# A decoder of two layers on eight cores: another order in the mixing and feed-forward stage, the up matrix made on POOL, and the last butterfly level taken into the rotation

**Trace summary.** The page is one execution under the profiler, slowest core; times in us unless marked ns, Lnnn a source line. Parts: engine busy times, 40 slices in busy tenths (PEclk is TensorE's granted clock), DMA queues, the critical chain, the costliest instruction groups (busy, mean ns, idle before and its releaser), DMA issues.

```text
span 161.9 us, 2595 instructions; the slowest of 8 cores (158.1 to 161.9 us)
## 1 busy us (share of the span) xinstructions
PE 124.5 (77%) x1002; PEld 77.8 (48%) x1002; DVE 92.0 (57%) x240; ACT 66.5 (41%) x109; POOL 52.0 (32%) x96
## 2 busy tenths in 40 slices
PE   6996898982719365667285999997986998999980
PEld 2563364552518121666263788576434553344560
DVE  0039994629557976869965201853369871167442
ACT  3112959896850423202335222144015666503310
POOL 6084777922169037780003400000085000020001
PEclk9999999997555978559968569999999999999998
DMA  4999999980000000000000000000000000000000
GB/s 116 220 316 316 317 325 315 307 296 16 0 4 0 4 0 0 0 0 0 0 0 0 4 0 0 2 4 0 4 0 0 0 4 0 0 0 4 0 0 32
DMA packets 2972, 10.54 MB, mean 65 GB/s; under 512 B 592, under 2 KB 1168, under 8 KB 2320
## 3 DMA queue, kind: packets, MB, share of 16 engines
q1 hardware_dynamic: 2816, 9.85, 19.6%
q10 hardware_dynamic: 144, 0.52, 1.1%
HBM read 10.24 MB, written 0.13 MB: 64 GB/s over the span
## 4 chain that ended last, share of the span: by engine, by line
PE 52%; DVE 23%; ACT 8%; issue 6%; POOL 5%; DMA 3%; POOLq 0%; DVEq 0%; ACTq 0%
PE PS L1557 4%; PE PS L435 4%; POOL STEPS L747 4%; PE PS L189 3%; DMA FRONT<-in_xq 3%; PE PS L1387 3%; PE PS L448 3%; PE PS L402 2%; PE PS L1061 2%; PE PS L1572 2%; PE PS L591 2%; DVE TDT L977 2%; PE PS L1377 2%; PE PS L468 2%; PE PS L1067 2%
## 5 line engine op out<-in xcount | busy, mean ns | idle before, releaser
L638 ACT ACTIVATE STEPS<-PS,FRONT 128x1024 f32<-128x1024 f32 x12 | 12.7, 1120 | 4.2 <-PE PS L435 4.2
L747 POOL TENSOR_TENSOR STEPS<-STEPS 128x256 f32<-128x256 f32 (+1 forms) x10 | 11.3, 1128 | 9.1 <-DVE STEPS L943 8.3
L174 POOL TENSOR_SCALAR e_RS<-e_AG 128x1 f32<-128x1 f32 x2 | 0.6, 304 | 33.4 <-DVE e_AG L163 33.4
L1476 DVE TENSOR_REDUCE x_NM<-PS 128x4 f32<-128x1024 f32 x8 | 9.6, 1220 | 1.8 <-PE PS L1377 1.8
L435 PE MATMUL PS<-QM,QK 32*128 32x512 f32 x48 | 9.0, 635 | 1.7 <-DVE QM L871 1.3
L189 PE MATMUL PS<-WARM 128*128 128x512 bf16 x39 | 10.2, 386 | 0.0
L1450 ACT ACTIVATE STEPS<-PS 128x512 f32<-128x512 f32 x16 | 8.6, 597 | 2.4 <-PE PS L1387 2.0
L786 POOL TENSOR_SCALAR_AFFINE_SELECT STEPS<-STEPS 128x1024 f32<-128x1024 f32 x8 | 8.6, 1093 | 3.0 <-ACT STEPS L638 3.0
L174 POOL TENSOR_SCALAR c_RS<-c_AG 128x1 f32<-128x1 f32 x1 | 0.2, 221 | 26.5 <-DVE c_AG L163 26.5
L174 POOL TENSOR_SCALAR RS<-AG 128x1 f32<-128x1 f32 x4 | 0.9, 224 | 21.9 <-DVE AG L163 21.9
L1557 PE MATMUL PS<-GU,STEPS 128*128 128x512 f32 x16 | 7.4, 598 | 0.0
(11 more groups left out here) (259 smaller groups left out, 299.8 us busy)
## 6 DMA issues: line engine op xcount, KB each, us to landing
GU<-in_GU SPq DMA_DIRECT2D x1, 2048.0 KB, 16.9
RAW<-in_gate SPq DMA_DIRECT2D x1, 1024.0 KB, 10.8
RAW<-in_up SPq DMA_DIRECT2D x1, 1024.0 KB, 14.0
RAW<-in_down SPq DMA_DIRECT2D x1, 1024.0 KB, 16.4
DN<-in_DN SPq DMA_DIRECT2D x1, 1024.0 KB, 18.2
CST<-in_const SPq DMA_DIRECT2D x1, 549.0 KB, 18.0
FRONT<-in_xq ACTq DMA_DIRECT2D x1, 512.0 KB, 4.7
FRONT<-in_Wvg SPq DMA_DIRECT2D x1, 512.0 KB, 8.2
```

Source lines behind the costliest of these rows:

```text
L638: nc.scalar.activation(PR[:, s, :, :, :].rearrange("p g i q -> p (g i q)"), bank(M, 2 * (s % 3), 2), ACT.Exp, bias=bias, scale=0.125).then ...
L747: nc_eng.tensor_tensor(halves(dst, first, size, h)[which], lo, hi, op).then_inc(done, 1)
L1476: nc.vector.tensor_reduce(NM[:, n // 2 * 2 * GX + n % 2:(n // 2 + 1) * 2 * GX:2], bank(M, 2 * (n % 2), 2).rearrange("p (g k) -> p g k", g=GX),
```

**Starting point.**

- three runs, us: 163.91, 166.36, 166.39 (median 166.36)
- the profiled execution's own time: 163.62
- its span on the slowest core: 161.9 (cores: 158.1 to 161.9)
- busy in the span, us: PE 124.5, DVE 92.0, ACT 66.5, POOL 52.0
- chain that ended last: PE 52%, DVE 23%, ACT 8%, issue 6%, POOL 5%, DMA 3%
- mean granted TensorE clock: 0.892 on core 5, 0.936 on the best core

**Task.**

```
layer 0
  q, k = tanh(x Wq'), tanh(x Wk');  v = sigmoid(x Wv')        32 heads of 8
  a    = softmax(q k' / 8 + distance * log 0.45, causal) v
  a    = (v_emb1 * a + v_emb0 * (1 - a)) Wo' * sigmoid(x Wg')
  x1   = layernorm(x + a)
  graph: sim = (ctx Wq')(ctx Wk')', the 76 largest of each row kept,
         A = sigmoid(sim) masked, symmetrised;  x1 = layernorm(x1 + graph term)
  h_bitlinear(y, w) = act_quant(fwht(y)) weight_quant(w)'
     fwht: Walsh-Hadamard transform over the last axis, / sqrt(n)
     act_quant: round(y * 127 / max|y|) per token; weight_quant: ternary, threshold half of mean|w|
  f    = h_bitlinear(silu(h_bitlinear(x1, gate)) * h_bitlinear(x1, up), down)   256 -> 1024 -> 256
  x2   = layernorm(x1 + f)
layer 1
  causal attention of 16 heads of 16 with latent keys and values, layernorm,
  cross attention of 32 query heads over 8 context heads, a mixture of 8 experts (two kept), layernorm
```

**Change tried.**

1. *Mixing.* Query copies: DVE makes two before it copies the similarities, ACT one, POOL one. Keys come in two halves, so that the first scores need only the first. Scores are issued in pairs of steps. Values go to bank 6; the gate products move to the end, one tile at a time. ACT copies both sums; its sums of raw weights stand at the same place, after them.
2. *Ternary matrices.* The up matrix becomes two: TUT holds 1 above the threshold, UNDER -1 below its negative, both made by POOL in halves, and the up product is the sum over both. Gate and down are made in halves as before, on ACT and DVE; the down matrix between the butterflies of tile 1.
3. *Feed-forward.* The two tiles are laid into each other; tile 0 is rounded by ACT. The third butterfly level is gone: the rotation multiplies both 512-halves by [H, H] and [H, -H] (256 columns) and adds them in PSUM, and the down products read their rows in the matching order.
4. *POOL's list.* The preparation of the context comes after the butterflies, not before.
5. *Next stage.* Queries of both tiles' own rows in one product of 128 columns, not two of 64.

The diff, cut to what the prediction speaks of:

```diff
@@ def tensor(pe): scores, weigh
-        def scores(s):
-            (kt, qt), o, h = STEPS[s]
-            if s >= 3:
-                pe.wait_ge(exped, s - 2)
-            for g in (2 * h, 2 * h + 1):
+        def scores(pair):
+            if pair:
+                pe.wait_ge(exped, 2 * pair - 1)
+            for g in range(G0):
+                s = 2 * pair + g // 2
+                (kt, qt), o, h = STEPS[s]
...
-        pe.wait_ge(picked_pool, 2)
+        pe.wait_ge(picked_act, 1)
+        pe.wait_ge(picked_pool, 1)
         pe.wait_ge(picked_dve, 2)
         scores(0)
+        by_channel("k", 7, 1, k_ps)
...
@@ gate_up, rotate_hidden
-        def gate_up(a):
+        def gate_up(a, half):
...
+            pe.wait_ge(tern_up, half + 1)
+            for part in (M.TUT, UNDER):
+                for c in range(CH):
+                    last = nc.tensor.matmul(bank(M, 2 + half), Q1T[a][:, c, :], part[:, c, cols],
+                                            start=c == 0 and part is M.TUT, stop=c == CH - 1 and part is UNDER)
...
         def rotate_hidden(a):
-            for half in range(2):
-                pe.wait_ge(hT_sb, 2 * a + half + 1)
-                for j in range(HJ):
-                    last = nc.tensor.matmul(hbank(a, half)[:, j * P:(j + 1) * P], HT[a][:, half * HJ + j, :], M.HAD[:, 0:P],
-                                            start=True, stop=True)
-                last.then_inc(h2, 1)
+            pe.wait_ge(hT_sb, 2 * (a + 1))
+            for j in range(HJ):
+                out = hbank(a, j // 2)[:, (j % 2) * S:(j % 2 + 1) * S]
+                nc.tensor.matmul(out, HT[a][:, j, :], M.HAD[:, 0:2 * P], start=True, stop=False)
+                last = nc.tensor.matmul(out, HT[a][:, HJ + j, :], M.HAD[:, P:3 * P], start=False, stop=True)
+                if j % 2:
+                    last.then_inc(h2, 1)
...
         turn_tokens(0)
+        rotate(0)
+        turn_rounded(0)
         turn_tokens(1)
-        rotate(0)
+        gate_up(0, 0)
         rotate(1)
+        gate_up(0, 1)
         reorder(0)
         reorder(1)
-        turn_rounded(0)
-        gate_up(0)
         turn_rounded(1)
-        gate_up(1)
+        gate_up(1, 0)
+        gate_up(1, 1)
...
@@ def scalar(act)
+        nc.scalar.activation(QM[:, 1, :, :].rearrange("p o t -> p (o t)"), QT[:, :, :].rearrange("p o t -> p (o t)"), ACT.Copy,
+                             scale=M.EARLY[:, E_PICK + 1:E_PICK + 2]).then_inc(picked_act, 1)
...
+        exponentials(11)
+        sums(1)
+        gates(1, 0, D)
...
@@ def gpsimd(pool)
         norm_root(M, pool, t, [1], stats, 3, rooted)
+        def over(half):
+            pool.wait_ge(scale_sb, 1)
+            view = columns(half)
+            nc.gpsimd.tensor_scalar(M.TUT[:, :, half * HF:(half + 1) * HF], view(RAW[1]), HALVES[:, 1:2], None, ALU.is_gt).then_inc(overs, 1)
+        def under(half):
+            view = columns(half)
+            nc.gpsimd.tensor_scalar(view(OVER[1]), view(RAW[1]), HALVES[:, 4:5], -1.0, ALU.is_lt, ALU.mult).then_inc(tern_up, 1)
+        over(0)
         norm_root(M, pool, t, [1], stats, 4, rooted, eps=GAM[:, 4:5])
+        under(0)
+        over(1)
+        under(1)
+        for a in range(TPS):
+            for level in range(2):
+                for half in range(2):
+                    butterflies(pool, nc.gpsimd, ALU.subtract, 1, a, half, level, subbed)
...
@@ def vector(dve)
-        dve.wait_ge(scale_sb, 1)
-        ternary(0, M.TGT, tern_gate)
+        dve.wait_ge(ld_c, 16)
         quantise(0)
+        norm_apply(M, dve, Y[:, 1:2, :], M.X[:, 1:2, :], [1], rooted, 4).then_inc(x_done, 1)
+        ternary_gate(0)
+        ternary_gate(1)
+        hidden_scale(0)
+        hidden(0, 0)
         quantise(1)
-        ternary(1, M.TUT, tern_up)
...
+        hidden(0, 1)
+        hidden_scale(1)
+        sums(0, 0)
+        hidden(1, 0)
+        sums(0, 1)
+        hidden(1, 1)
+        sums(1, 0)
+        ternary_down(0)
+        sums(1, 1)
+        ternary_down(1)
         quantise_hidden(0)
...
@@ causal: queries
-                for i in range(TPS):
-                    for c in range(CH):
-                        last = nc.tensor.matmul(bank(M, 1)[:, g * P + i * HALF:g * P + (i + 1) * HALF],
-                                                M.WQ[:, c, g * P:(g + 1) * P], own[:, c, i, i, :], start=c == 0, stop=c == CH - 1)
+                for c in range(CH):
+                    last = nc.tensor.matmul(bank(M, 1)[:, g * P:(g + 1) * P], M.WQ[:, c, g * P:(g + 1) * P], own[:, c, :, :],
+                                            start=c == 0, stop=c == CH - 1)
```

385 lines of the change are left out of this document (204 added, 181 removed).

**After the run.** Faster: a run takes 4.5% less time than it did.

The changed kernel takes **157.21 us** (median of 10 runs, 156.89 to 157.35); the kernel before, on the same chip, 165.3 (10 runs, 163.79 to 166.46). The ratio is 0.955 (95% interval 0.951 to 0.959): 4.5% faster. The forecast was 159.0, with 154.5 to 165.5 as its range. The profiled execution took 158.8 us against 163.62, 4.8 less where the sum said 5.3. Runs in which a die ran at a lower clock are left out of the ratios. The medians differ by more (8.1 us) than the profiled executions for two reasons: the kernel before has two levels of time (163.8 and 166.4) and was profiled on the lower one, and the changed kernel's profiled execution is 1.6 above its median.

The account below looks back on a forecast made before the run. It took the mixing tail and feed-forward stage to be a chain of waits changing engine every microsecond. Savings of 4.3 there and 1.0 in queries, 5.3 off 163.62, gave 158.3; plus 0.7, 159.0 us, range 154.5 to 165.5.

Parts of the forecast that it names:

- the last leg: Feed-forward end, from tile 1's rotation to the last down products: 76.2 to 80.6 us, before the clock charge of 1.3.
- The 0.7 added for a second level of time: Whole kernel: its runs may split into two levels like the old ones, so 0.7 us was added to 158.3.
- The front's start: Mixing: scores start at 10.9 us instead of 14.76; last weighing ends at 32.4, HALVES comes at 40.7.
- The 3 us won in front are spent at this point: At HALVES: the front's 3 us only bring tile 0 of X to 40.1; HALVES stays at 40 to 41.
- The profit ... without the up matrix in DVE's queue: Feed-forward: with two tiles interleaved and POOL making the up matrix, last multiply ends at 65.5 us instead of 69.0.
- rival 1: POOL's "under" comparisons cost 4.0 us each, adding 2.3 on POOL: 160.6 profiled, 161.5 predicted; chance 0.18.
- Blocking: DVE and POOL: each can hold up the other for a whole instruction, delaying X of tile 1 and both gate halves.
- The rotation: TensorE, feed-forward: third level moved in, a tile's rotation grows from 2.05 to 4.0 us, or 3.8 to 6.5; clock charge 1.3.
- Rival 2: POOL at line rate: the four comparisons take 1.1 us each, about 2.9 less, 155.4 profiled; chance 0.22.
- Rival 3: TensorE's clock stays low, half of 2.4 GHz from tail to down products: 8.2 us more, 166.5; chance 0.13.
- Queries: Next stage: 16 records of 128 columns instead of 32 of 64 take 1.0 us less (0 to 1.7).
- Context: POOL's context preparation, some 5 us, moves behind the last subtraction, 69.7 to 75, wanted at 80.6: counted at nothing.

Follow-up runs that it names:

- experiment 1: The changed kernel with DVE's two query blocks again behind its first round of maxima: 164.3 us, ratio 1.000.
- experiment 2: The changed kernel with ACT's absolute sums of gate and up moved into earlier idle stretches and the thresholds made before tile 1's value: 157.07 us, ratio 0.961.
- experiment 3: The changed kernel with the up matrix made on ACT and DVE again, in halves, none of it on POOL: 153.94 us, ratio 0.941.
- experiment 5: The changed kernel with the third butterfly level back on DVE and POOL and the rotation again in records of 128 columns: 158.6 us, ratio 0.969.
- experiment 6: The changed kernel with products of the zero tile in TensorE's gaps from the mixing tail to tile 0's hidden turn: 155.56 us, ratio 0.946.
- experiment 8: Kernel of experiment 3 with queues reordered: 151.37 us; plus zero-tile products in three gaps: 149.28; last kernel, plus Wk loaded first and POOL's add-then-multiply: 152.3 to 157.2.

**Why the prediction was right, and where it was not.**

The sum came out within 0.5 us of the profiled time (158.3 against 158.8), but not by its own steps: the front, which it put at nothing, turned out to carry the gain; taking the up matrix off DVE, which it counted as a profit, cost 3.3 us; and the last leg and the stage behind it were off by 1.0 and 0.5 in opposite directions. That they add up is luck. The 0.7 added for a second level of time had no ground either: the changed kernel's median is 157.21, 1.6 under its profiled execution.

- **The front's start** (10.9): 10.3 to 11.9. On the slowest core the key product waits for the landing of Wk (1.10 us), no longer for DVE. The last weighing (32.4) ended at 33.35, 31.8 to 32.6 on the others, and HALVES (40.7) came at 41.37, 39.8 to 40.4 on the others. Right in their numbers.
- **"The 3 us won in front are spent at this point"**: this step failed. HALVES stands where it stood because the change had moved the absolute sums behind the last weighing; with DVE's query blocks late again it comes at 47.6 (experiment 1), and making it 2 us earlier wins nothing (experiment 2). X of tile 1 was at 48.0 before and is at 46.8, 44.8 to 45.8 on the other cores, not at 48.2. From the end of the last weighing to the end of the down products the slowest core needs 49.55 us (82.90 - 33.35) against 50.90 (86.23 - 35.33). But core 5 of the kernel before ran its last down products at the low clock, 3.50 us where the changed kernel needs 1.91; that is 1.6 us, more than the whole 1.35. By the medians of the eight cores this stretch is 49.3 us before and 49.4 after, and the last weighing ends at 35.7 before and 32.4 after. Within the stretch, HALVES comes 5.5 us behind the last weighing before and 7.9 after, 2.4 later by the change's own order on ACT, and the down products end 44.7 us behind HALVES before and 41.2 after. At HALVES it therefore looks as if the front's 3.3 us were spent and something like them won behind it; experiments 1 and 2 show that the front is what the gain hangs on and that those 2.4 us cost nothing.
- **"The profit ... without the up matrix in DVE's queue"**: this step failed too, and had the wrong sign, 3.3 us (experiment 3): without it the stretch of the last point falls from 49.4 to 45.3 us. It was half a mis-sized term: over took 2.95 (2.85 said), under 3.73 (2.85 said; rival 1 had 4.0). The other half is that each later half waits for the end of that row: the forecast's own list had the up matrix's last piece at 55.1, and no alternative beside it in which DVE, idle for 2.17 us before 44.61, did the work in 1.28 us a half.
- **Blocking**: assumed to last as long as POOL reads, so that X of tile 1 and both gate halves wait (first multiply 58.05). Beside a comparison it lasts 0.85 to 0.97 us from POOL's start, and the first multiply ended at 52.00. The rows from which the forecast took it were right for other pairs of instructions (last section). The last, 65.60, met its forecast of 65.5 only because the second waited until 58.1 for under, and the third until 63.5 for ACT, which made a sign of the down matrix first.
- **The rotation**: tile 0's 5.2 us and tile 1's 3.7, 8.9 together, where 4.0 and 6.5 bounded each and two of 4.0 with 1.3 for the clock make 9.3. With the 1.3, the turn of tile 1 should end at 72.9 and its rotation at 77.5; they ended at 72.94 and 77.38. The wait that the clock pays for is in TensorE's row: 2.32. Undoing the third level costs 1.4 us, part of which may be the place of DVE's addition (experiment 5).
- **The last leg**, from the end of tile 1's rotation to the end of the down products, is a mis-sized term: 4.4 us forecast, 5.52 measured, so that the end (81.9 with the 1.3) came at 82.90. From the rounding on the forecast had 0.8 + 0.55 + 0.7 + 0.5; the trace has 3.67, since the turn takes 1.09 before the products can begin and they then run for 1.91.
- **Rival 1** held for under alone. **Rival 2**, POOL at line rate, is excluded: a comparison costs 2.9 to 3.7 us over 1024 elements. The Trainium skill, GPSIMD Engine Reference, section Engine selection, calls one-input work roughly line-rate; the runs agree for add-multiply pairs (0.69 for 512) and not for single operations (1.57) or comparisons (2.0 with a second operation).
- **Rival 3**: the clock did fall, on core 2 from about 39 to 53, from 56 to 60, from 66 to 70 and from 87 to 93, but not for the whole stage. The sign that the forecast named for it, PEclk 5 behind 66 us, did come, for tile 0's rotation alone. Filling the gaps gave 1.6 us back (experiment 6), and the clock is what made the front worth twice its length. The Trainium skill, TensorE: Matmul & The Clock Gate, Part 1, ties the clock to how busy TensorE has been. The traces agree in the main: there are falls behind waits of 3.23, 4.06, 2.32 and 1.92 us, and ahead of tile 0's rotation none stands behind a wait of 1.52 to 1.79. The length of one wait does not settle it: cores 1, 3 and 4 of the kernel before fell some 5 us behind one of 1.31, and core 3 of the last kernel of experiment 8 kept its clock behind one of 1.68 where core 1 lost it behind 1.92.
- **Queries**: 1.2 between the profiled executions, 1.0 forecast, and 1.7 at equal clocks; all that lies behind the down products gave 1.5 (4.8 less 3.3). **Context**: POOL's copies run from 69.8 to 73.7, wanted at 82.7, hidden as said.

Open: why the second level of the kernel before (166.4) vanished with the change. In both profiled executions the clocks between 82 and 96 us differ from core to core (on core 5 before 0.50 from 90 to 96, on core 1 1.00), which may be where it comes from; no run here isolates it. Nor does any run take back the order in which the two tiles are laid into each other, or the context's place on POOL, so what these two parts give by themselves is not shown.

**What to carry to other kernels.**

Before work is called "off the bound engine", write down when its last piece ends on the new one and who waits for it; an engine that is idle where the work is wanted (DVE here, 2.17 us before its first scales) may beat a free one that is two to three times slower. A start that is late by a few us may not only be late: if TensorE loses its clock in the wait, the records behind it take twice as long, and the price was about double here (experiment 1); where the clock was kept, it was the delay alone (core 3, end of experiment 8). The reverse, cheap products in TensorE's waits, paid 1.6 and 2.1 us. When a milestone stands still after a change, undo the parts one by one before saying that a gain was spent there: a number that did not move may be two moves that cancel. And compare a stretch on all cores, not on the slowest of each execution: 1.6 us of what seemed won behind the last weighing was the clock of one core.
